# Local layers: entry norms of groups 1 to 7 moved from the prologue into steps 0 to 6, rotary tables scaled in two parts

## The diff under test

In the prologue only group 0 is measured, normalized, transposed and copied. For groups 1 to 7, step i (0 to 6) measures group i+1 on VectorE, takes its reciprocal deviation on ScalarE, and normalizes its four tiles on VectorE; step i+1 transposes them on TensorE into the bank that the step's small matmuls share, and ScalarE copies both halves into y (before, VectorE copied the upper one). The normalized tiles are held in the last chunk of the MLP's gate buffer, four tiles at a time. The projections of layer 0 wait for the copies of their group. The rotary tables of a layer are made in two parts: those of q in the last step of the layer before (for layer 0 at the start of step 0), those of k behind the first rotation of the layer.

```diff
@@ -1984,8 +1984,44 @@
         ln_stats, ln_moments = z[:, 0:TILES * 6].rearrange("p (t e) -> p t e", e=6), msq[:, 0:TILES * 2].rearrange("p (t e) -> p t e", e=2)
         ln_var, ln_log, ln_rstd = (yc[:, k * TILES:(k + 1) * TILES] for k in range(3))
         room = rot[:].rearrange("p a b n -> p (a b n)")
-        xn = room[:, 0:TILES * D].rearrange("p (t d) -> p t d", d=D)
-        rows = room[:, TILES * D:TILES * D + DEPTH * 2 * HD].rearrange("p (l m d) -> p l m d", m=2, d=HD)
+        rows = room[:, 0:DEPTH * 2 * HD].rearrange("p (l m d) -> p l m d", m=2, d=HD)
+        xn = y_last.rearrange("p (t d) -> p t d", d=D)
+        tiles_of = lambda g: range(g * GT, (g + 1) * GT)
+
+        def measure(dve, g):
+            for tile in tiles_of(g):
+                dve.bn_stats(ln_stats[:, tile, :], x[:, tile, :]).then_inc(stats_done, 1)
+            for tile in tiles_of(g):
+                dve.wait_ge(stats_done, tile + 1)
+                dve.bn_aggr(ln_moments[:, tile, :], ln_stats[:, tile, :]).then_inc(moments_done, 1)
+            dve.wait_ge(moments_done, GT * (g + 1))
+            dve.tensor_scalar(ln_var[:, g * GT:(g + 1) * GT], ln_moments[:, g * GT:(g + 1) * GT, 1], LN_EPS, None, ALU.add).then_inc(var_done, 1)
+
+        def root_x(act, g):
+            of_g = slice(g * GT, (g + 1) * GT)
+            act.wait_ge(var_done, g + 1)
+            act.activation(ln_log[:, of_g], ln_var[:, of_g], ACT.Ln).then_inc(log_done, 1)
+            act.wait_ge(log_done, g + 1)
+            act.activation(ln_rstd[:, of_g], ln_log[:, of_g], ACT.Exp, scale=-0.5).then_inc(rstd_ready, 1)
+
+        def normalize_x(dve, g):
+            dve.wait_ge(rstd_ready, g + 1)
+            if g:
+                dve.wait_ge(turned, g)
+            for tile in tiles_of(g):
+                dve.tensor_scalar(xn[:, tile % GT, :], x[:, tile, :], ln_moments[:, tile, 0:1], ln_rstd[:, tile:tile + 1],
+                                  ALU.subtract, ALU.mult).then_inc(normed, 1)
+
+        def turn_x(pe, g):
+            pe.wait_ge(normed, GT * (g + 1))
+            for tile in range(GT):
+                last = pe.transpose(banks[:, X_BANK, tile * P:(tile + 1) * P], xn[:, tile, :], consts["ident"])
+            last.then_inc(turned, 1)
+
+        def copy_x(act, g):
+            act.wait_ge(turned, g + 1)
+            for side, a in y_sides(g):
+                act.copy(a, seqs(banks[side, X_BANK, :])).then_inc(y_ready, 1)
 
         with nc.Block() as block:
             @block.sync
@@ -2008,25 +2044,12 @@
 
             @block.vector
             def _(dve):
-                for tile in range(TILES):
-                    dve.bn_stats(ln_stats[:, tile, :], x[:, tile, :]).then_inc(stats_done, 1)
-                for tile in range(TILES):
-                    dve.wait_ge(stats_done, tile + 1)
-                    dve.bn_aggr(ln_moments[:, tile, :], ln_stats[:, tile, :]).then_inc(moments_done, 1)
-                dve.wait_ge(moments_done, TILES)
-                dve.tensor_scalar(ln_var, ln_moments[:, :, 1], LN_EPS, None, ALU.add).then_inc(var_done, 1)
+                measure(dve, 0)
                 dve.memset(up_half[:], 16.0 * float(np.log(2.0))).then_inc(started, 1)
                 dve.memset(up_full[:], 32.0 * float(np.log(2.0))).then_inc(started, 1)
                 dve.memset(eps[:], LN_EPS).then_inc(started, 1)
                 dve.memset(y[high, :, 0:1], 0.0).then_inc(started, 1)
-                dve.wait_ge(rstd_ready, 1)
-                for tile in range(TILES):
-                    dve.tensor_scalar(xn[:, tile, :], x[:, tile, :], ln_moments[:, tile, 0:1], ln_rstd[:, tile:tile + 1],
-                                      ALU.subtract, ALU.mult).then_inc(normed, 1)
-                    if tile % GT == GT - 1:
-                        g = tile // GT
-                        dve.wait_ge(turned, g + 1)
-                        dve.tensor_copy(y[high, 2 * g:2 * g + 2, 1:SEQ + 1], seqs(banks[high, g, :])).then_inc(y_high, 1)
+                normalize_x(dve, 0)
                 dve.wait_ge(rows_in, 32)
                 dve.tensor_reduce(most[:].rearrange("p l m -> p (l m)"), rows.rearrange("p l m d -> p (l m) d"), AX_X, ALU.max,
                                   apply_absolute_value=True).then_inc(peaked, 1)
@@ -2036,21 +2059,12 @@
             @block.scalar
             def _(act):
                 act.preload_act_table_set(EXP_LN)
-                act.wait_ge(var_done, 1)
-                act.activation(ln_log, ln_var, ACT.Ln).then_inc(log_done, 1)
-                act.wait_ge(log_done, 1)
-                act.activation(ln_rstd, ln_log, ACT.Exp, scale=-0.5).then_inc(rstd_ready, 1)
-                for g in range(GROUPS):
-                    act.wait_ge(turned, g + 1)
-                    act.copy(y[low, 2 * g:2 * g + 2, 0:SEQ], seqs(banks[low, g, :])).then_inc(y_low, 1)
+                root_x(act, 0)
+                copy_x(act, 0)
 
             @block.tensor
             def _(pe):
-                for g in range(GROUPS):
-                    pe.wait_ge(normed, (g + 1) * GT)
-                    for tile in range(GT):
-                        last = pe.transpose(banks[:, g, tile * P:(tile + 1) * P], xn[:, g * GT + tile, :], consts["ident"])
-                    last.then_inc(turned, 1)
+                turn_x(pe, 0)
 
         with nc.Block() as block:
             @block.tensor
@@ -2070,6 +2084,8 @@
                     if c % 4 == 0:
                         if g == 0:
                             pe.wait_ge(quad_loaded[quad], 16 * (layer + 1))
+                        if layer == 0 and quad == 0:
+                            pe.wait_ge(y_ready, 2 * (g + 1))
                         if layer and quad == 0:
                             pe.wait_ge(joined, 2 * ((layer - 1) * GROUPS + g) + 2)
                     at = quad * QUAD_COLUMNS + (c % 4) * P
@@ -2217,6 +2233,9 @@
                         project_v(2 * i + 1)
                     if (e := within(2 * (i - 2) + 1)) is not None:
                         score(e)
+                    if 1 <= i < GROUPS:
+                        take_x(y_ready, 2 * (i + 1))
+                        turn_x(pe, i)
                     if (G := mlp_at(i, 6)) is not None:
                         project_out(G, 0)
                     if (G := mlp_at(i, 11)) is not None:
@@ -2327,6 +2346,10 @@
                         square(4 * i + 2)
                     if (e := within(2 * (i - 2) + 1)) is not None:
                         exp(e)
+                    if 1 <= i < GROUPS:
+                        copy_x(act, i)
+                    if i < GROUPS - 1:
+                        root_x(act, i + 1)
                     if (G := mlp_at(i, 8)) is not None:
                         square_mlp(G)
                     if (G := mlp_at(i, 9)) is not None:
@@ -2342,18 +2365,18 @@
 
             @block.vector
             def _(dve):
-                def scale_tables(layer):
-                    for m in range(2):
-                        for half in range(2):
-                            scale = scales[:, layer, 2 * m + half:2 * m + half + 1]
-                            dve.tensor_scalar(table[:, m, 0, half, :], base[:, m, 0, :], scale, None, ALU.mult).then_inc(tabled, 1)
-                            dve.tensor_scalar(table[:, m, 1, half, :], base[:, m, 1, :], scale, (-1.0 if half else 1.0), ALU.mult, ALU.mult)\
-                                .then_inc(tabled, 1)
-                    dve.wait_ge(tabled, 8 * (layer + 1))
+                def scale_tables(layer, m):
+                    for half in range(2):
+                        scale = scales[:, layer, 2 * m + half:2 * m + half + 1]
+                        dve.tensor_scalar(table[:, m, 0, half, :], base[:, m, 0, :], scale, None, ALU.mult).then_inc(tabled, 1)
+                        dve.tensor_scalar(table[:, m, 1, half, :], base[:, m, 1, :], scale, (-1.0 if half else 1.0), ALU.mult, ALU.mult)\
+                            .then_inc(tabled, 1)
 
                 def rotate_start(c):
                     n, m, half = c // 4, c // 2 % 2, c % 2
                     k = 2 * n + m
+                    if n % STEPS == 0 and half == 0:
+                        dve.wait_ge(tabled, 8 * layer_of(n) + 4 * m + 4)
                     dve.wait_ge(qk_projected, c + 1)
                     if k >= ROTATED and half == 0:
                         dve.wait_ge(scored, (k - ROTATED) // 2 * 2 + 2)
@@ -2421,9 +2444,11 @@
 
                 for i in range(LAST + 1):
                     if i < N:
+                        if i == 0:
+                            scale_tables(0, 0)
+                        rotate_start(4 * i)
                         if i % STEPS == 0:
-                            scale_tables(i // STEPS)
-                        rotate_start(4 * i)
+                            scale_tables(i // STEPS, 1)
                     if 1 <= i <= N:
                         clamp(i - 1)
                     if (e := within(2 * (i - 2))) is not None:
@@ -2431,6 +2456,10 @@
```

(10 more changed lines are left out.)

## The computation

```python
def _layernorm(x, axis=-1, eps=1e-05):
    m = jnp.mean(x, axis=axis, keepdims=True)
    v = jnp.var(x, axis=axis, keepdims=True)
    return (x - m) / jnp.sqrt(v + eps)
...
def shift_tokens(t):
    a, s = jnp.split(t, 2, -1)
    s = jnp.pad(s, ((0, 0), (1, 0), (0, 0)))[:, :-1]
    return jnp.concatenate([a, s], -1)
...
    q = l2norm(q) * qs
    k = l2norm(k) * ksc
    ...
    q = q * cos * scale + rotate_half(q) * sin * scale
    k = k * cos * inv + rotate_half(k) * sin * inv
    out = local_attention(q, k, v)
...
for i in range(DEPTH):
    x = attn_layer(shift_tokens(x), Wqkv[i], q_scale[i], k_scale[i], Wo[i]) + x
    x = ffn_layer(shift_tokens(x), ln_g[i], ln_b[i], W1[i], b1[i], W2[i], b2[i]) + x
...
x = x + _L3_ffn_ref(_layernorm(x, axis=-1), ...)
```

## Where the time went without the edit

| | us |
|---|---|
| time, median of 3 runs (lowest, highest) | 6674.99 (6667.99, 6676.01) |
| the profiled execution's own time | 6673.66 |
| its span | 6671.7 |
| PE busy | 6019.7 (90% of the span) |
| DVE (VectorE) busy | 4298.8 (64%) |
| ACT (ScalarE) busy | 3498.0 (52%) |
| POOL (GpSimd) busy | 2177.9 (33%) |

### One profiled run, no edit

How to read it: one execution, slowest core, us unless ns; L and a number is a source line. 1 busy time by engine, 2 the same in 40 slices (tenths; PEclk the granted TensorE clock), 3 DMA queues, 4 the chain that set the end, 5 groups by cost and what they waited for, 6 DMA issues and landing times. The chain is left out here.

```text
span 6671.7 us, 128206 instructions
## 1 busy us (share of the span) xinstructions
PE 6019.7 (90%) x50977; PEld 3423.6 (51%) x50977; DVE 4298.8 (64%) x7539; ACT 3498.0 (52%) x5752; POOL 2177.9 (33%) x1461
## 2 busy tenths in 40 slices
PE   7999988999967777999769999999999999999998
PEld 4666665444532223666535555555555555555554
DVE  3444443443338887233668888888787878787885
ACT  3434332666524443444535656666666666666664
POOL 0000000222204444000035555555555555555553
PEclk9999987999968888999879999999999999999998
DMA  1000000222110000000011111111111111111111
GB/s 54 1 1 1 1 1 3 54 51 51 45 31 0 0 0 0 1 0 0 1 42 33 33 46 36 33 43 39 33 43 39 36 40 41 31 36 44 37 38 26
DMA packets 183710, 175.11 MB, mean 26 GB/s; under 512 B 24165, under 2 KB 174214, under 8 KB 182918
## 3 DMA queue, kind: packets, MB, share of 16 engines
q1 hardware_dynamic: 183142, 167.21, 10.5%
HBM read 30.82 MB, written 2.10 MB: 5 GB/s over the span
## 5 line engine op out<-in xcount | busy, mean ns | idle before, releaser
L2467 POOL TENSOR_TENSOR local_ssum<-local_sq 128x512 f32<-128x512 f32 x384 | 695.1, 1810 | 2149.9 <-ACT local_sq L2255 2149.3
L2475 POOL TENSOR_TENSOR local_rot<-local_rot,local_inv_all 128x512 f32<-128x512 f32 x768 | 961.2, 1284 | 84.1 <-DMA local_inv_all<-local_inv 83.4
L2076 PE MATMUL banks<-local_y,local_Wqkv 128*128 128x512 f32 x1536 | 821.8, 617 | 64.2 <-ACT local_sq L2255 61.4
L860 POOL TENSOR_TENSOR cosine_summed<-cosine_probs 128x512 f32<-128x512 f32 x128 | 162.7, 1271 | 1653.3 <-ACT cosine_probs L750 1653.2
L2277 ACT ACTIVATE local_probs<-local_probs,local_npeak 128x1152 f32<-128x1152 f32 x384 | 482.7, 1257 | 356.5 <-DVE local_probs L2381 356.5
L2381 DVE TENSOR_TENSOR local_probs<-banks,band 128x576 f32<-128x576 f32 x768 | 545.9, 752 | 184.9 <-PE banks L2111 179.5
L2361 DVE TENSOR_TENSOR local_rot<-banks,local_rotary_scaled 128x512 f32<-128x512 f32 x768 | 525.1, 684 | 190.3 <-PE banks L2076 184.5
L2255 ACT ACTIVATE local_sq<-banks 128x512 f32<-128x512 f32 x768 | 459.4, 598 | 244.2 <-DVE local_sin L2362 237.2
L2271 ACT COPY local_v<-banks 128x512 f32<-128x512 f32 x384 | 224.9, 586 | 595.3 <-PE banks L2089 594.8
L2111 PEld LDWEIGHTS banks<-local_rot 32*128 32x128 f32 x12288 | 415.5, 185 | 225.1 <-issue 200.0
L2368 DVE TENSOR_TENSOR local_rot<-local_rot,local_sin 128x1024 f32<-128x1024 f32 x384 | 504.5, 1314 | 40.8 <-DVE local_sin L2362 0.9
(11 more groups left out here) (400 smaller groups left out, 10821.5 us busy)
## 6 DMA issues: line engine op xcount, KB each, us to landing
local_inv_all<-local_inv SPq DMA_DIRECT2D x768, 128.0 KB, 2.7
cosine_inv_all<-cosine_inv SPq DMA_DIRECT2D x256, 128.0 KB, 2.6
local_Wqkv<-in_L_ffn_Wqkv_quads SPq DMA_DIRECT2D x36, 256.0 KB, 3.0
local_Wo<-in_L_ffn_Wo_quads SPq DMA_DIRECT2D x6, 512.0 KB, 4.3
experts_w_W<-in_L_ffn_W SPq DMA_DIRECT2D x1, 2048.0 KB
out<-x SPq DMA_DIRECT2D x8, 256.0 KB, 2.3
local_W<-in_L_ffn_W SPq DMA_DIRECT2D x12, 170.5 KB, 2.3
cosine_w_Wqkv<-in_L_attn_w_kv SPq DMA_DIRECT2D x1, 1024.0 KB
```

Source lines behind the costliest of these rows:

```text
L2076: pe.matmul(seqs(banks[:, QK_BANK, :]), Wqkv[:, at:at + P], y_group(g), start=True, stop=True).then_inc(qk_projected, 1)
L2467: pool.tensor_tensor(ssum[:, n % 2, m, :], sq[:, 0, :], sq[:, 1, :], ALU.add).then_inc(square_summed, 1)
L2475: pool.tensor_tensor(a, a, twice(inv_all[:, n % 2, m, of_seq(s)]), ALU.mult).then_inc(united, 1)
```

## Expected

TensorE waits for the prologue, whose end passes from VectorE's work to the issuing of the loads; later, VectorE has little room in steps 2 to 6. 6675 - 22.6 + 6.5 - 2.7 = 6656 us, range 6645 to 6667.

## Timing with the edit

About level: a run takes 0.16% less time than it did.

The changed kernel takes 6663.45 us (median of 22 runs) against 6675.02 us for the kernel before (22 runs). The medians differ by 11.6 us. The ratio of the means is 0.9984, with a 95% interval of 0.9979 to 0.9990: 10.7 us faster (6675.02 x 0.0016), by 0.16%. The profiled execution's span went from 6671.7 to 6661.4 us, 10.3 us less.

The account below looks back on a forecast made before the run.

Parts of the forecast that it names:

- the likeliest case of the prediction: Whole kernel: faster by over 0.2%, chance 0.77; within 0.2% had 0.19, slower by over 0.2% had 0.04.
- The prologue: Ahead of the first projection: seven of eight rounds leave, load issuing sets the end, projection starts near 3375.4, -22.6 us.
- The work that comes back in steps 0 to 6: Per step, 2.3 us on VectorE, 1.7 us on ScalarE, about 1 us of transposes on TensorE; together +6.5 us.
- the stretching of steps 2 to 6: VectorE, busy 14.20 of 16 us, delays the rotation and so the next projection: 1.3 us a step, together +6.5 us.
- Steps 0 and 1: Engines wait for each other most of the time there, so the returned work should fit.
- The tables: Split at layer starts: 0.5 us gained for each of five layers, 0.2 us for the first, -2.7 us.
- The way to a slower kernel: Seven steps each stretch by all work put into VectorE and ScalarE, 4 us: +28 against -22.6, some 6680 us; slower: 0.04.

## Afterwards

### Why the prediction was right in direction and too high in size

The prediction was 6656 us, 18.7 us below the time before; the kernel gained 10.7 us. The time lies in the range of 6645 to 6667 us, but the likeliest case of the prediction, a gain over 0.2%, did not come: it is 0.16%.

**The prologue: right.** It was said that seven of eight rounds of normalizing, transposing and copying leave the stretch ahead of the first projection, that issuing the loads then sets its end near 3375.1, and that 22.6 us go. The last load was issued at 3375.06, and the first projection came 22.28 us earlier. This earlier start is the main cause of the measured gain: the steps gave back 14.2 of the 22.3 us. The other half of the change, the split of the tables, is not needed for it: with the tables made in one piece again, the ratio to the kernel before was 0.9985, beside 0.9984.

**The work that comes back in steps 0 to 6: the mechanism right, the size half.** The step that failed is the stretching of steps 2 to 6, put at 1.3 us a step and 6.5 us together. These five grew by 13.9 us, and steps 0 to 6 by 14.2 us. That term alone is 7.4 us too low, which is most of the 8.0 us between the forecast gain of 18.7 us and the measured 10.7 us. Three things were left out of it.

First, VectorE's insertion was priced by the rows of the prologue, where GpSimd is idle: 1.11 us for four normalizing operations. In the steps they take 2.05 us, so VectorE has about 3.4 us more to do in a step and not 2.3 us.

Second, only one path was counted. ScalarE's copies and small operations (1.6 us) stand ahead of the square of the fourth projection, which the next step's projection waits for; VectorE's normalizing stands ahead of that projection's rotation. With VectorE's part (statistics and normalizing of groups 1 to 7) put back into the prologue, steps 1 to 5 still grew by 12.2 us, though in part through a lowered clock; with ScalarE's part put behind that square, by 10.3 us; in the changed kernel it was 10.1 us. Only with both together did it fall, to 5.4 us, of which 2.7 us came in one step with a lowered clock; the three steps at full clock then grew by 2.4 us together, against 6.7 us in the changed kernel. Either engine was enough to hold up the steps.

Third, step 6 was taken for one like the others. It is the step in which the output projection of the first group begins, and that writes the bank which the transposes have just filled. TensorE waited 3.72 us for ScalarE to copy them out, and the granted clock then fell from its upper level (2.4 GHz) to the lower (1.2 GHz), which cost 1.67 us more: 5.3 us in one step. With the transposes and copies of that step placed earlier, the wait was 1.88 us and the step 2.0 us shorter. What was left of the wait ended with the same copies, which then stood behind ScalarE's square of the third projection.

**Steps 0 and 1: right in sum, by luck.** It was said that the work fits there. Step 0 lost 1.1 us, but step 1 gained 1.5 us, so there it did not fit: with VectorE's part put back into the prologue, step 1 grew by only 0.3 us. Step 0 lost as much in that kernel (1.2 us), so its loss does not come from VectorE's work fitting there. It runs at a higher granted clock: over the first 16 us from the first projection the mean is 0.61, against 0.50 in the kernel before.

**The tables: -2.7 us forecast, not shown.** The thirty steps around the five changes of layer were 4.3 us shorter than before. But in the other four kernels that also had the split, these sums lay from 4.9 us below to 3.2 us above that of the kernel before, and with the tables in one piece it was 0.8 us above. What the forecast left out is that the tables of q, in the step ahead, run beside GpSimd. There one of these operations takes up to 1.36 us in the changed kernel, where the longest takes 0.35 us without the split. At the second change of layer TensorE waited some 2.75 us for VectorE for this reason, in the changed kernel as in the four others with the split. The steps from 7 on were only 0.4 us shorter in sum, since those away from the changes of layer came out 3.9 us longer, more than in the five other kernels, whose code there is the same (0.4 to 2.1 us). Why was not settled.

**The way to a slower kernel** that the prediction named as the strongest was that each of seven steps stretches by 4 us, +28 us. The steps stretched by 2 us on average, half of that, and that kept the kernel on the faster side.

### What to carry to other kernels

Work that leaves a prologue is worth only what the prologue's next limit leaves free, and it must be priced where it goes: by durations beside the engines that run there, and against each path through the step, not only the busiest engine. When two engines each get work on paths of about equal length, taking back either alone may show nothing, as here; only the run without both tells. And before a shared buffer is given one more user, look for the one step in which its next user follows directly.

### What the runs showed of the hardware

Beside GpSimd, VectorE's normalizing operations took longer in jumps and not in proportion. In the changed kernel the 32 normalizing operations take 336 ns in the median and up to 1328 ns, by the view of their line:

```profile
L2012 DVE TENSOR_SCALAR local_gate<-x,local_mlp_sq,local_mlp_yc x32: 332/336/1328, 3364.4 to 3501.0; 128x128 f32<-128x128 f32 x32
```

In the prologue four of them take 1.11 us; in the steps, next to GpSimd's sum of squares, 2.05 us. In step 3, GpSimd's sum runs from 3442.02 to 3443.78, and VectorE's group of four from 3442.58 to 3444.63: its surplus of 0.94 us is about what is left of GpSimd's operation when it starts, 1.20 us, less the 0.28 us (a quarter of 1.11 us) which one operation of VectorE would have taken.

The Trainium skill, "SBUF — State Buffer", section "SBUF: two separate sides", says that VectorE, in a mode that uses two ports or with two inputs in SBUF, and GpSimd take a shared pair of ports under an exclusive lock, and that the later one waits for the whole of the other's instruction. The longest operation of 1328 ns, against 336 ns in the median, agrees with that.

Short stands of TensorE inside busy steps were seen ahead of falls of its clock. With VectorE's statistics and normalizing put back into the prologue, a stand of 1.94 us at the end of steps 3 and 4 came ahead of a stretch at half clock, in which the v projection took 1.91 us instead of 1.02 us. In the changed kernel the stand at the end of step 3 was 1.42 us, and all of step 4 ran at the full clock. So freeing VectorE left the steps no shorter also because ScalarE's wait, now alone, came with a loss of clock. In the changed kernel the stand of 2.75 us at the second change of layer was followed by a q projection at full clock, 1.13 us; with ScalarE's copies put behind the square, a stand of 2.75 us at the same place was followed by the same projection in 2.08 us. So equal stands were followed by either clock.
